# A grouped convolution in front of an FFN: the odd product copied into the conv bank by ScalarE, y transposed from PSUM

### Which function is being tuned?

```python
# x (64, 64, 1024), cond (64, 128), conv weight (64, 16, 9) in 4 groups
y = conv1d(x, weight, padding=4, groups=4) + (cond @ c_weight.T)[:, :, None] + bias[None, :, None]
z = y @ W.T + b                                   # W (1024, 1024)
u = einsum('bsd,edr->ebsr', y, A)                 # 8 experts, rank 16
m = einsum('ebsr,ero,e->bso', u, Bm, p)
gamma = minimum(0.5 * norm(z) / (norm(m) + 1e-6), 1.0)
out = x + z + gamma * m
```

### What does the change do?

ScalarE copies the odd product, with the row's addend as the bias of the activation, into both halves of the group's PSUM bank (`seed`), and the two other products accumulate on it (`start=False`). In step 0 ScalarE copies the addend alone (`first_seed`). Each conv bank is opened once by a matmul of zeros. The bank's layout becomes (n, half, i), so that VectorE transposes y straight from PSUM; its two additions and the buffers `odd_part` and `y` go. On TensorE a group's conv is in two parts, with parts of z between them. The order of the hand-written first steps is changed on ScalarE, VectorE and GpSimd, and the load of `rows` goes ahead of the first `toep`.

```diff
-        conv_ps = [... (f"conv_ps{i}", [P, 2, NB, I], F32) ...]
+        conv_ps = [... (f"conv_ps{i}", [P, NB, 2, I], F32) ...]
 # TensorE
-            def conv(t, g):
-                pe.wait_ge(x_lo_ready, group_count(t, g))
...
-                pe.wait_ge(conv_biased, group_count(t, g) - 2)
-                for c, ps in enumerate((odd_ps, conv_ps[g % 2][:, 0, :, :], conv_ps[g % 2][:, 1, :, :])):
...
+            def conv_odd(t, g):
+                pe.wait_ge(x_lo_ready, group_count(t, g))
+                pe.wait_ge(conv_seeded, group_count(t, g) - 1)
+                product(odd_ps.rearrange("p n i -> p (n i)"), g, 0).then_inc(odd_done, 1)
+
+            def conv_rest(t, g):
+                pe.wait_ge(conv_seeded, group_count(t, g))
+                for s in range(2):
+                    mm = product(conv_ps[g % 2][:, :, s, :], g, 1 + s, first=False, seeded=True)
                 mm.then_inc(conv_done, 1)
             def first_conv(g):
...
+                pe.wait_ge(conv_seeded, g + 1)
...
             pe.wait_ge(warm_set, 1)
+            for bank in conv_ps:
+                pe.matmul(bank[...], warm[:, :], warm[:, :].unsqueeze(1).to_broadcast([P, BANK // P, P]),
+                          start=True, stop=True).then_inc(conv_opened, 1)
             keep_warm(m_ps[:, 1, :], WARM)
...
             def step(t, par, turn):
                 f, fp = t - 1, 1 - par
                 u(f, fp)
-                for part in range(3):
-                    z(f, fp, 0, 0, part)
-                conv(t, 0)
+                z(f, fp, 0, 0, 0)
+                conv_odd(t, 0)
+                z(f, fp, 0, 0, 1)
+                z(f, fp, 0, 0, 2)
+                conv_rest(t, 0)
                 z(f, fp, 0, 0, 3)
+                conv_odd(t, 1)
...
 # ScalarE
+            def first_seed(g):
+                act.wait_ge(rows_ready, 1)
+                act.wait_ge(conv_opened, g % 2 + 1)
+                if g >= 2:
+                    act.wait_ge(y_turned, g - 1)
+                copy(conv_ps[g % 2][...], row_add[:, g, 0:NB].unsqueeze(2).to_broadcast([P, NB, J])
+                     ).then_inc(conv_seeded, 1)
+
+            def seed(t, g):
+                act.wait_ge(odd_done, odd_count(t, g))
+                act.wait_ge(y_turned, group_count(t, g) - 2)
+                for n in range(NB):
+                    put = act.activation(conv_ps[g % 2][:, n, :, :],
+                                         odd_ps[:, n, :].unsqueeze(1).to_broadcast([P, 2, I]), ACT.Identity,
+                                         bias=row_add[:, g, bass.ds(t * NB + n, 1)])
+                put.then_inc(conv_seeded, 1)
...
             first_high(0)
+            first_seed(0)
+            first_seed(1)
             first_high(1)
             w_high(0)
             first_high(2)
             y_high(0, 0, 0)
+            first_seed(2)
             first_high(3)
             y_high(0, 0, 1)
+            first_seed(3)
...
 # VectorE
             def turn_y(t, g):
-                dve.wait_ge(conv_biased, 4 * t + g + 1)
+                dve.wait_ge(conv_done, 4 * t + g + 1)
...
-                              y[:, g % 2, :, :].rearrange("p n j -> p (n j)")).then_inc(y_turned, 1)
+                              conv_ps[g % 2][:, :, :, :].rearrange("p n s i -> p (n s i)")).then_inc(y_turned, 1)
...
             first_low(0)
-            first_low(1)
             dve.wait_ge(rows_loaded, 16)
             dve.wait_ge(rows_summed, 1)
             dve.tensor_tensor(row_add[:, :, :], ...).then_inc(rows_ready, 1)
-            biased_turned(0, 0)
-            biased_turned(0, 1)
+            first_low(1)
+            turn_y(0, 0)
+            turn_y(0, 1)
...
             first_bias(0, 0)
+            turn_y(1, 0)
+            turn_y(1, 1)
             dve.wait_ge(a_hi_ready, 1)
             rest(a_lo[:, :, :], ...).then_inc(a_ready, 1)
-            biased_turned(1, 0)
...
```

More of the change, by code:

```diff
@@ L57, in build @@
         x_keep = sb("x_keep", [P, 2, W2, L])
-        odd_part = sb("odd_part", [P, NB, I])
-        y = sb("y", [P, 2, NB, J])
         yt = sb("yt", [P, 2, NB, J])
@@ L89, in build @@
         m_ps = ctx.enter_context(nc.psum_tensor("m_ps", [P, H, BANK], F32))
-        conv_ps = [ctx.enter_context(nc.psum_tensor(f"conv_ps{i}", [P, 2, NB, I], F32)) for i in range(2)]
+        conv_ps = [ctx.enter_context(nc.psum_tensor(f"conv_ps{i}", [P, NB, 2, I], F32)) for i in range(2)]
         odd_bank = ctx.enter_context(nc.psum_tensor("odd_ps", [P, 2, NB, I], F32))
@@ L112, in build @@
             sem(s) for s in ("odd_done", "conv_done", "u_done", "z_done", "m_done"))
-        differences_ready, odd_biased = sem("differences_ready"), sem("odd_biased")
+        differences_ready, conv_opened, conv_seeded = (
+            sem(s) for s in ("differences_ready", "conv_opened", "conv_seeded"))
         x_hi_ready, x_lo_ready, y_hi_ready, u_hi_ready, squared = (
             sem(s) for s in ("x_hi_ready", "x_lo_ready", "y_hi_ready", "u_hi_ready", "squared"))
-        conv_biased, y_turned, y_lo_ready, u_lo_ready = (
-            sem(s) for s in ("conv_biased", "y_turned", "y_lo_ready", "u_lo_ready"))
+        y_turned, y_lo_ready, u_lo_ready = (sem(s) for s in ("y_turned", "y_lo_ready", "u_lo_ready"))
         z_biased, gamma_steps, out_ready, m_free = (
@@ L196, in load_first @@
                              xc[0, :, g * (EVEN + ODD):(g + 1) * (EVEN + ODD)]).then_inc(first_x_loaded[g], 16)
+                if g == 0:
+                    sp.dma_start(small[:, :], rows).then_inc(rows_loaded, 16)
                 sp.dma_start(toep_nat[:, g, 1:3, :].rearrange("p c m -> p (c m)"),
@@ L200, in _ @@
             load_first(0)
-            sp.dma_start(small[:, :], rows).then_inc(rows_loaded, 16)
             load_first(1)
@@ L272, in _, with three @@
         def _(pe):
-            def three(ps, pairs, first=True, last=True):
+            def three(ps, pairs, first=True, last=True, seeded=False):
                 for i, (lh, ll, rh, rl) in enumerate(pairs):
@@ L276, in three, with product @@
                         mm = pe.matmul(ps, a, b, start=(first and i == 0 and k == 0),
-                                       stop=(last and i == len(pairs) - 1 and k == 2))
+                                       stop=(last and i == len(pairs) - 1 and k == 2), skip_group_check=seeded)
                 return mm
-            def conv(t, g):
-                pe.wait_ge(x_lo_ready, group_count(t, g))
-                if not (isinstance(t, int) and (t, g) == (1, 0)):
-                    pe.wait_ge(odd_biased, odd_count(t, g) - 1)
-                pe.wait_ge(conv_biased, group_count(t, g) - 2)
-                for c, ps in enumerate((odd_ps, conv_ps[g % 2][:, 0, :, :], conv_ps[g % 2][:, 1, :, :])):
[L286 to L291, removed]
+            def product(ps, g, c, **kw):
+                cols = slice(c * ODD, (c + 1) * ODD)
+                return three(ps, [(toep_hi[:, g, c, :], toep_lo[:, g, c, :],
+                                   xs_hi[:, g % 2, cols], xs_lo[:, g % 2, cols])], **kw)
+            def conv_odd(t, g):
+                pe.wait_ge(x_lo_ready, group_count(t, g))
+                pe.wait_ge(conv_seeded, group_count(t, g) - 1)
[4 more added lines that the diff above has]
+                    mm = product(conv_ps[g % 2][:, :, s, :], g, 1 + s, first=False, seeded=True)
                 mm.then_inc(conv_done, 1)
@@ L296, in first_conv @@
                 pe.wait_ge(x_lo_ready, g + 1)
-                if g >= 2:
-                    pe.wait_ge(conv_biased, g - 1)
+                pe.wait_ge(conv_seeded, g + 1)
                 even_hi, even_lo = (v[:, g % 2, 0:EVEN].rearrange("p (n i) -> p n i", n=NB) for v in (xs_hi, xs_lo))
@@ L302, in first_conv @@
                 t0, t1 = ((toep_hi[:, g, c, :], toep_lo[:, g, c, :]) for c in (1, 2))
[L303 to L306, removed]
+                three(conv_ps[g % 2][:, :, 0, :],
+                      [(*t0, even_hi[:, :, 0:I], even_lo[:, :, 0:I]), (*t1, odd_hi, odd_lo)], first=False, seeded=True)
+                three(conv_ps[g % 2][:, :, 1, :],
+                      [(*t0, odd_hi, odd_lo), (*t1, even_hi[:, :, 1:], even_lo[:, :, 1:])], first=False, seeded=True
+                      ).then_inc(conv_done, 1)
             def u(f, par):
@@ L355, in _ @@
             pe.wait_ge(warm_set, 1)
+            for bank in conv_ps:
+                pe.matmul(bank[:, :, :, :].rearrange("p n s i -> p (n s i)"), warm[:, :],
+                          warm[:, :].unsqueeze(1).to_broadcast([P, BANK // P, P]),
+                          start=True, stop=True).then_inc(conv_opened, 1)
             keep_warm(m_ps[:, 1, :], WARM)
@@ L368, in _ @@
                 first_z(0, 0, part)
-            for part in range(3):
+            for part in range(2):
                 first_z(1, 0, part)
             pe.wait_ge(sum_ready, 1)
-            conv(1, 0)
+            conv_odd(1, 0)
+            first_z(1, 0, 2)
+            conv_rest(1, 0)
+            conv_odd(1, 1)
```

(86 more changed lines are left out.)

### Where does the old version spend its time?

One profiled execution on the slowest core, in us unless ns is written; L12 is line 12 of the kernel. 1 busy time (PEld: TensorE's weight loads), 2 busy tenths in 40 slices (PEclk: granted clock), 3 DMA queues, 4 the chain that ended last, 5 costly groups with the idle time before them and its releaser, 6 DMA issues.

```text
span 535.9 us, 8074 instructions
## 1 busy us (share of the span) xinstructions
PE 520.8 (97%) x2777; PEld 449.2 (84%) x2777; DVE 347.6 (65%) x543; ACT 184.8 (34%) x292; POOL 209.8 (39%) x196
## 2 busy tenths in 40 slices
PE   7789999999999999999999999999999999999994
PEld 7677888888888888888888888888888888888883
DVE  5998485784747667474775748577474767748423
ACT  6463343323433323342332424332243332333211
POOL 2673444243444325344233544324344432533220
PEclk9989999999999999999999999999999999999998
DMA  8715242231414223132231413223141422331101
GB/s 282 313 41 194 82 157 80 100 119 59 157 39 154 82 83 132 59 131 65 105 130 47 169 44 133 79 98 118 59 159 38 156 80 98 118 99 63 54 21 58
DMA packets 20892, 56.98 MB, mean 106 GB/s; under 512 B 2320, under 2 KB 2960, under 8 KB 20880
## 3 DMA queue, kind: packets, MB, share of 16 engines
q1 hardware_dynamic: 20880, 56.83, 30.3%
HBM read 40.05 MB, written 16.78 MB: 106 GB/s over the span
## 4 chain that ended last, share of the span: by engine, by line
PE 91%; DVE 5%; issue 3%; POOL 1%; ACT 0%; DVEq 0%; POOLq 0%
PE z_ps L276 62%; PE conv_ps L276 8%; PE side L276 8%; PE m_ps L276 8%; PE odd_ps L276 4%; PE m_ps L340 1%; DVE yT_lo L543 1%; DVE wt_lo L543 1%; DVE xs_lo L543 1%; POOL x_keep L749 0%; DVE yt L566 0%; DVE y L578 0%; DVE a_lo L543 0%; DVE y L558 0%; PE side L359 0%
## 5 line engine op out<-in xcount | busy, mean ns | idle before, releaser
L276 PE MATMUL z_ps<-wt_hi,yT_hi 128*128 128x512 f32 x512 | 200.3, 391 | 3.7 <-DVE yT_lo L543 3.7
L762 POOL TENSOR_TENSOR x_in<-x_in 128x256 f32<-128x256 f32 x120 | 100.9, 863 | 259.7 <-DMA x_in<-in_xc 259.7
L276 PE MATMUL z_ps<-wt_lo,yT_hi 128*128 128x512 f32 x512 | 200.1, 391 | 0.0
L276 PE MATMUL z_ps<-wt_hi,yT_lo 128*128 128x512 f32 x512 | 199.2, 389 | 0.0
L276 PEld LDWEIGHTS z_ps<-wt_hi,yT_hi 128*128 128x128 f32 x512 | 96.4, 188 | 22.1 <-POOL wt_lo L769 2.4
L276 PEld LDWEIGHTS z_ps<-wt_hi,yT_lo 128*128 128x128 f32 x512 | 96.2, 188 | 20.6
L276 PEld LDWEIGHTS z_ps<-wt_lo,yT_hi 128*128 128x128 f32 x512 | 96.4, 188 | 17.0
L425 ACT ACTIVATE xs_hi<-x_in 128x768 fp32r<-128x768 f32 (+1 forms) x62 | 52.1, 841 | 149.5 <-PE conv_ps L276 143.5
L749 POOL TENSOR_TENSOR x_keep<-x_keep,zb 128x1024 f32<-128x1024 f32 x29 | 70.7, 2438 | 32.3 <-DVE zb L599 32.3
L425 ACT ACTIVATE yT_hi<-yt 128x512 fp32r<-128x512 f32 x64 | 40.5, 633 | 121.1 <-DVE yt L566 121.1
L543 DVE TENSOR_TENSOR xs_lo<-x_in,xs_hi 128x768 fp32r<-128x768 f32 (+1 forms) x62 | 72.4, 1168 | 5.0 <-ACT xs_hi L425 4.8
(11 more groups left out here) (67 smaller groups left out, 628.6 us busy)
## 6 DMA issues: line engine op xcount, KB each, us to landing
x_keep<-in_x SPq DMA_DIRECT2D x32, 512.0 KB, 3.8
x_in<-in_xc SPq DMA_DIRECT2D x62, 258.0 KB, 2.7
out<-x_keep SPq DMA_DIRECT2D x31, 512.0 KB, 2.6
stage<-in_w SPq DMA_DIRECT2D x4, 512.0 KB, 6.3
x_keep<-in_w SPq DMA_DIRECT2D x4, 512.0 KB, 10.5
stage<-in_xc SPq DMA_DIRECT2D x2, 258.0 KB, 5.3
zb<-in_toep SPq DMA_DIRECT2D x4, 128.0 KB, 4.7
b_rows<-in_b SPq DMA_DIRECT2D x1, 512.0 KB, 9.4
```

Of the source, the lines that this page charges most:

```text
L276: mm = pe.matmul(ps, a, b, start=(first and i == 0 and k == 0), stop=(last and i == len(pairs) - 1 and k == 2))
L762: pool.tensor_tensor(differences(t, g, s), even_blocks(t, g)[:, :, s:s + I], odd_blocks(t, g), ALU.subtract).then_inc(differences_ready, 1)
```

### How fast was the old version?

| | before |
|---|---|
| median of 3 runs | 538.47 us (538.36 to 540.3) |
| profiled execution | 538.0 us, span 535.9 us |
| mean granted clock of TensorE | 0.994 |
| TensorE matmul busy | 520.8 us, 97% |
| VectorE busy | 347.6 us, 65% |
| ScalarE busy | 184.8 us, 34% |
| GpSimd busy | 209.8 us, 39% |
| L552, odd_part from odd_ps, 128x256 | 60 x 418 ns |
| L558, y from conv_ps, 128x512 | 60 x 692 ns |
| L578, y of step 0, 128x512 | 4 x 682 ns |
| L566, transpose, 128x512 | 64 x 712 ns |
| granted clock, 30 to 35 us and 35 to 40 us | 0.91 and 0.75 |

### What was expected?

TensorE was taken to bound the steps, leaving only the opening to matter: 3 us lost at the first z against 3 us won from VectorE's lighter load. Forecast 538.3 us, range 535 to 542.5 us.

### Faster or slower?

The kernel needs nearly the same time, 0.29% more.

The changed kernel takes 540.15 us (median of 7 runs, 540.05 to 540.79) against 538.54 us before (7 runs): ratio 1.0029, 95% interval [1.0017, 1.0041]. It is slower by 0.3%, where 538.3 us was forecast.

What follows compares the result with a forecast made beforehand.

Steps and rivals of the forecast that it cites:

- TensorE bounds the steps and the seeds find their time there: Steps, 60 to 495 us: TensorE is busy throughout, so less VectorE work buys nothing if the seed wait is met.
- at most 2.5 us was allowed: Steps: the seed is four ScalarE activations, at most 4 x 0.63 = 2.5 us, with two or more z parts covering it.
- the change takes no time from TensorE in the steps: Steps: nine conv products a group stay, only order and output layout change, so no column is taken from TensorE.
- the opening loses 3 us at the first z: Opening: first conv waits for side product, row_add and seed; first z near 16 us instead of 13.28 us, 3 us lost.
- 9.7 us had been reckoned: Opening, ScalarE: both seeds precede the second group's high copy, moving it from 6.60 us to about 9.7 us.
- VectorE's lighter load wins about 3 us back: Opening: VectorE's lost work shortens TensorE's idle stretches of 1.98, 1.83 and 0.71 us; about 3 us counted on.
- a's low part behind two transposes: Opening, VectorE: this order holds the first u product, so only about 3 us of the possible win was counted.
- the 5 to 6 us to be had: Opening: the very most to win from TensorE's three idle stretches plus some low clock behind the second one.
- About 7 us of work: Opening: VectorE, nearly full from 20 to 45 us, was said to lose about 7 us of work.
- idle stretches in the opening bring the low clock back: Rival: opening delay not absorbed, each new idle stretch lowers the clock, about 542.5 us; slower by over 0.5% had chance 0.22.

### Why was the prediction wrong?

The forecast was 538.3 us, no change, as 3 us lost at the first conv and 3 us won on VectorE. Measured were 540.15 us against 538.54 us, ratio 1.0029 [1.0017, 1.0041]. The main cause: the first conv now waits for the row's addend and a seed, which puts the first z matmul 1.25 us later behind the side product (the matmuls for the row's addend, before the first conv), and nothing behind it won that back. The old waits went, but the opening's new order makes TensorE wait elsewhere: 1.78 us at the first odd product, 1.92 us at the first u product, and 1.41 us at m of the second tile, the last two for VectorE. With the opening's order altered at three places on VectorE and ScalarE, and nothing else, the kernel took 537.47 us, ratio 0.9965 [0.9951, 0.9979] to the kernel before: the change can be a gain, and its order in the opening had made it a loss.

- That TensorE bounds the steps and the seeds find their time there: right. TensorE has no idle time from 60 to 495 us in either kernel, and four seeds take 1.10 us on ScalarE, where at most 2.5 us was allowed. So 47 us less work on VectorE bought nothing in the steps.
- That the change takes no time from TensorE in the steps: not quite. A step grew from 31.78 to 31.82 us, 0.56 us over 14 steps. With one odd product joined to the products ahead of it, a step took 31.80 us, so the 0.04 us go with the two more blocks of 256-column products between those of 512 columns. Six products on the new layout take as long as before (0.71 and 0.72 us). The forecast had no term for it.
- That the opening loses 3 us at the first z: the mechanism was right, the size was not. The first z came at 14.60 us, not near 16 us, so 1.3 us were lost (13.28 us before). ScalarE had both seeds out by 8.7 us and began the second group's high copy at 8.63 us, where 9.7 us had been reckoned. That this delay is passed on was shown with the order altered at those three places: with the seeds of step 0 from zeros as well, the row's addend left out there, the loop's first u product came 1.37 us nearer to the side product, and the time fell from 537.47 to 535.02 us, more than this shift explains.
- That VectorE's lighter load wins about 3 us back: this is the step that failed. The waits of the kernel before (1.98, 1.83 and 0.71 us) did go, and so did the low clock that it met from 34 to 37 us in its profiled execution. But from the first z to the first u product of the loop, where the hand-written opening ends, the changed kernel took 43.11 us against 42.97 us: it won nothing. TensorE's idle stretches there add up to 6.50 us, against 5.23 us before.
  - The forecast named a's low part behind two transposes, and took it as a deduction from the 5 to 6 us to be had; it measured 1.92 us. VectorE had time for it, since it sat idle for 1.82 us ahead of the second transpose, and a's low part stood behind that.
  - It didn't see that `finish`, which frees m's bank, hangs on the bias of the third z tile, put behind four low parts, and on the norms 3.28 us behind that. The bank came free 19.1 us behind the first u product in both kernels; the kernel before, slowed by its low clock and the wait of 0.71 us, came to it just then, and the changed one 1.41 us too early.
  - About 7 us of work were said to go from VectorE between 20 and 45 us. VectorE's additions come to that over all eight groups of the first two steps, but only 3.3 us of them lie in that stretch, where VectorE's busy time fell from 24.0 to 20.2 us.
  - Moving a's low part alone brought the ratio to 1.0000 [0.9990, 1.0009], moving the bias of the third z tile alone to 1.0005 [0.9994, 1.0016]. Both together, with a seed put ahead of a weight copy on ScalarE and `finish` ahead of a low part of x on VectorE, brought it to 0.9965, and the stretch from the side product to the loop's first u product to 48.66 us, against 51.76 us in the changed kernel and 50.37 us before.
- That idle stretches in the opening bring the low clock back: right as a danger, and not steady. After the wait of 1.92 us at the first u product the clock stayed up in the profiled execution of the changed kernel and went down in that of the kernel with only the bias of the third z tile moved, where 24 u products took 4.06 instead of 2.98 us. With a's low part moved, and so without that wait, all ten executions of 538.8 to 540.0 us show a mean granted clock of 0.997 or 0.998.
- The tail is 0.29 us longer (7.87 against 7.58 us from the last z matmul to the end): ScalarE's last square begins 1.07 us after VectorE's last bias begins, before 0.79 us. Both kernels that leave out the row's addend in step 0 show 0.79 us or 0.78 us again. The forecast had no term for it, and no run isolates why.

### What carries over to other kernels?

Where one engine is busy without a break through the loop, work taken from another engine is worth only what the opening and the tail make of it, and those are set by the order of the operations: list for each operation that the bound engine waits for, what stands ahead of it in its queue. A wait that closes in a hand-ordered opening tends to show the next one behind it, so read the forecast's win as the distance between two marks of the bound engine, not as the sum of the waits that go. Two kernels that differ by some tenths of a per cent are better compared by such marks, counted from a common one, than by their times alone.

### What did the runs show of the hardware that had not been expected?

- An operation of 0.95 us on VectorE (low part of x, 768 elements, two SBUF inputs) took 3.16 us while GpSimd added 1024 elements in 2.68 us: moving an operation on VectorE can put it under one of GpSimd's, and it then ends only after GpSimd's has.
- Matmul outputs to a PSUM bank in runs of 64 elements with gaps of 64 were no slower (six products 0.71 us, against 0.72 us into a contiguous half).
- A block of 256-column products put between 512-column products on TensorE costs about 0.02 us: a step took 31.78, 31.80 and 31.82 us with four, five and six such conv blocks.
- The stretch of the warming matmuls at the start differs by up to 1.3 us between executions of kernels that run it alike (3.58 to 4.90 us for 46 matmuls). In the longest the matmuls stand 0.107 us apart to the end; in the shorter ones they draw together part of the way, as the trace's record of the upper clock begins earlier (3.95 us after the start in the shortest, 6.78 us in the longest).
